# Key and value projections from split fp16 operands, x1 in three buffers, reciprocals a tick earlier

## The chip, the cores and the metric

The kernel runs on one core of a Trainium2 chip. The metric is the device time of one execution in microseconds, the median of several runs. The profile is of one execution of its own.

## The reference

Thirty-two batches of 256 tokens of width 256 go through one gated cross-attention layer and one gated mixture of experts:

```python
x = x + tanh(g_xattn[0]) * xattn(layernorm(x), ctx, ctx, Wq, bq, Wk, bk, Wv, bv, Wo, bo)
x = x + tanh(g_ffn[0]) * ffn(layernorm(x), router_w, wg, wu, wd)

def xattn(query, key, value, ...):          # 16 heads of 16
    q, k, v = heads(query @ Wq + bq), heads(key @ Wk + bk), heads(value @ Wv + bv)
    weights = softmax(q @ k.T / sqrt(16))
    return merge(weights @ v) @ Wo + bo
```

`ffn` sends every token to 2 of 8 experts with a capacity of 1280 tokens each. All data are fp32. The change lies in `k` and `v` and around them.

## The kernel before

The program has two stages. `attention` handles one batch per step in a software pipeline over five batches; `experts` follows, with routing and the expert products, whose operands are already split into a high and a low fp16 part (three products for one).

In `attention` every engine runs its own function `step(i, r, turn)`, called by `run` for i from -1 to 36, with a hardware loop over the steady steps; r is i modulo the three buffers. Engines keep to the written order and meet through semaphores only. A step has eight ticks `t`, one for two heads. At step i the queries and keys of batch i are projected, scores and their maxima are taken for batch i-1 (`scores`, the value projection), exponentials and their products with the values for batch i-2 (`key_scores`, `p_v`), softmax sums and reciprocals for batch i-3, the output projection and x1 for batch i-4, and the second norm's rows and the router for batch i-5.

TensorE's order in a step: every tick begins with `key_scores(t)` (L547), then `scores(t)` (L532). Then comes, by tick: 0, transposed maxima and `p_v(3)`; 1, the key projection (L590, `wk_sb` by `cT`); 2, `p_v(0)` and transposes of `zr`; 3, the value projection (L605, `cT` by `wv_sb`); 4, maxima and `p_v(1)`; 5, the router (L619) and the output projection (L628); 6, `p_v(2)` and transposes of `z`; 7, the query projection of the next batch (L643). All four projections share one PSUM bank `ps_p`, so each waits until the one before it has been read out (`p_out`). There is one buffer of `ps_s` and one of `ps_k`: `scores(t)` waits for VectorE's maximum of tick t-1 (L879), `key_scores(t)` for ScalarE's exponential of tick t-1 (L718).

ScalarE, besides the exponentials, reads out biased queries and keys (L699, `q32`, `k32`), copies `u` (L746) and the transposed tiles `z2T`, `zT` (L708), and issues the DMAs of the softmax sums (L733, `rsum<-u`, tick 2, ahead of the biased keys). VectorE, besides the maxima, casts `qh` and `kh`, takes row statistics, adds the value bias in tick 4 (L899, `va`), makes x1 in tick 6 (L912, from the output projection in `ps_p` and `xb`; TensorE's query projection waits for it), and right behind it the reciprocals `rec` (L920). GpSimd forms the low parts `ql` (L447), `kl` (L471), then `xb` (L480), and multiplies `an` (L456).

`x1` is one buffer: L912 waits until the previous batch's x1 is stored (`x1_out`) and normed (`z2_done`). SP issues nearly all DMAs in one fixed queue. The head-stacked fp16 parts of queries and keys (`qa`, `ka`) are written by its DMAs; the last of a step are `ka<-kl` (L310), and `scores(0)` of the next step waits for them.

Of the kernel before, what the change touches and what calls it, by code (L numbers as in the profile page):

```python
# [19 lines left out]
P = 128  # L20
# [42 lines left out]
ROUTE_STEP = B + 2  # L63
GROUPS = ((0, TC * (ROUTE_STEP - LAG_E)), (TC * (ROUTE_STEP - LAG_E), T))
# [54 lines left out]
def attention(nc, dram, wsel, wts, ident, raw):  # L119
# [4 lines left out]
    with ExitStack() as es:  # L124
# [14 lines left out]
        rt_sb = sb("rt_sb", [P, KC, E])  # L139
        bq_raw = sb("bq_raw", [P, KC])  # L140
# [24 lines left out]
        cT = sb("cT", [P, NBUF, KC, S])  # L165
        q32 = sb("q32", [P, KC, S])
# [10 lines left out]
        va = sb("va", [P, NBUF, TC, KC, HM, 2 * HD])  # L177
# [12 lines left out]
        x1 = sb("x1", [P, TC, D])  # L190
# [31 lines left out]
        gate_ready = sem("gate_ready")  # L222
        waited = sem("waited")
# [7 lines left out]
        c_in = [sem(f"c_in{n}") for n in range(NBUF)]  # L231
        st1_done = sem("st1_done")
# [63 lines left out]
        def _(sp):  # L296
            sp.dma_start(xt[:, 0, :, :], token_rows(x, 0, D)).then_inc(x_in[0], 16)
            for dst, src in ((wq_sb, dram["wq"]), (wk_sb, dram["wk"]), (wv_sb, dram["wv"]), (wo_sb, dram["wo"]),
                             (rt_sb, dram["router"])):
                sp.dma_start(dst[:], src.rearrange("(c p) n -> p c n", p=P)).then_inc(const_in, 16)  # L300
# [11 lines left out]
            def step(i, r, turn):  # L312
# [27 lines left out]
                if active(i, -1):  # L340

                    if due(i - 1):
                        sp.wait_ge(p_mm, uses(i - 1, P_USES, P_V) + 1)
                    alone(sp)
                    sp.dma_start(cT[:, (r + 1) % NBUF, :, :], token_rows(ctx_t, i + 1, S)).then_inc(c_in[(r + 1) % NBUF], 16)
# [18 lines left out]
                if active(i, LAG_E):  # L364
# [4 lines left out]
                    sp.dma_start(token_rows(out, b, D), x1[:]).then_inc(x1_out, 16)  # L369
# [3 lines left out]
                if active(i, 0):  # L373

                    sp.wait_ge(kl_done, i + 1)
                    alone(sp)
                    stack(ka[r], 2, kl, k_stack)
                if active(i, LAG_D - 1):
# [5 lines left out]
                if active(i, LAG_C + 1):  # L384
# [3 lines left out]
                    sp.wait_ge(rec_done, b + 1)  # L388
                    alone(sp)
                    if due(b):  # L390
                        sp.wait_ge(rb_in, 16 * b)
                    alone(sp)
                    sp.dma_start(rinv.rearrange("(p n) -> p n", p=P), rec[:]).then_inc(rec_out, 16)
# [19 lines left out]
        def _(pool):  # L413
# [10 lines left out]
            for g in range(2):  # L424
                nc.gpsimd.memset(va[:, :, :, g, :, HD * (1 - g):HD * (2 - g)], 1.0).then_inc(const_pool, 1)
# [70 lines left out]
        def _(pe):  # L496
            pe.wait_ge(const_pool, POOL_CONSTS)
            pe.wait_ge(const_in, N_CONST)

            def transposes(src):  # L500
# [7 lines left out]
            def step(i, r, turn):  # L508
# [43 lines left out]
                def p_v(g, b, rr):  # L552
# [5 lines left out]
                    for c in range(TC):  # L558
                        for j in range(4):
                            s = 4 * g + j  # L560
                            last = nc.tensor.matmul(ps_v[g // 2][32 * j:32 * j + 32, (g % 2) * S:(g % 2 + 1) * S],  # L561
                                                    va[:, rr, c, g % 2, value_slot(s), :], pT[:, (s // 2) % NPT, s % 2, c, :],
# [11 lines left out]
                for t in range(PAIRS_B):  # L574
# [25 lines left out]
                    if t == 3 and active(i, LAG_B):  # L600

                        free(p_out, P_USES, P_V)
                        for c in range(TC):
                            for kc in range(KC):
                                last = nc.tensor.matmul(ps_p[:, c * D:(c + 1) * D], cT[:, rB, kc, c * P:(c + 1) * P],  # L605
                                                        wv_sb[:, kc, :], start=(kc == 0), stop=(kc == KC - 1))
# [43 lines left out]
        def _(act):  # L650
            act.wait_ge(const_in, N_CONST)
            nc.scalar.activation(g_tanh[:], g_raw[:], ACT.Tanh).then_inc(gate_ready, 1)
            act.wait_ge(const_dve, DVE_CONSTS)
# [6 lines left out]
            def step(i, r, turn):  # L660
                bC, bE = i - LAG_C, i - LAG_E
                rE, _ = lagged(r, turn, LAG_E)
                r1 = (r + 1) % NBUF
# [11 lines left out]
                def normed_again(b):  # L675
# [4 lines left out]
                    for c in range(TC):  # L680
                        last = nc.scalar.activation(zr[rE][:, c, :], x1[:, c, :], ACT.Identity, bias=sh2[:, c:c + 1],
# [974 lines left out]
```

## Time and profile before

| | us |
|---|---|
| median of 3 runs | 1494.22 (1488.73 to 1495.89) |
| the profiled execution | 1488.54 |
| its span, first to last instruction | 1486.8 |
| TensorE busy in the span | 1304.6 (88%) |
| VectorE busy | 917.5 (62%) |
| ScalarE busy | 695.3 (47%) |
| GpSimd busy | 472.0 (32%) |

Until about 660 us all engines are at work in the attention stage; around 700 to 800 us come routing and the lists of tokens, with TensorE nearly idle; from 800 us on the experts' products fill TensorE. Matmuls are pipelined and the ends of their records are modelled, so durations of neighbouring matmuls overlap; how long a block takes is read from the start of its first record to the start of the next block. In the trace an fp32 matmul of the program stands as two records. Idle time in brackets behind a row is that of the engine just before the instruction, with what ended it.

### The profile page before, as it was taken

The page shows a single profiled execution, that of the slowest core. Times are in us where ns is not written, and L with a number is a line of the kernel's source. Part 1 is how long each engine was busy: PE and PEld are TensorE (multiplying, and loading weights), DVE is VectorE, ACT ScalarE, POOL GpSimd, SP SyncE. Part 2 cuts the span into 40 slices and gives each one's busy share as a digit, 9 for nine tenths or more (in the row PEclk, how much of TensorE's full clock was granted, in tenths as well). Part 3 has the DMA queues.
Part 4 walks back from the last instruction along what each step waited for, and adds up shares of the span by engine and source line. Part 5 has one row for each costly group of instructions (what it writes and reads, how often), then busy time and mean ns, then how long its engine had stood idle before and what let it go on. Part 6 is the DMA issues. An engine that isn't in the chain of part 4 may idle for free.

```text
span 1486.8 us, 33672 instructions
## 1 busy us (share of the span) xinstructions
PE 1304.6 (88%) x12245; PEld 989.7 (67%) x12245; DVE 917.5 (62%) x1571; ACT 695.3 (47%) x1128; POOL 472.0 (32%) x581
## 2 busy tenths in 40 slices
PE   3899999999999999975124999999999999999995
PEld 2455555666656656533013889898888889898884
DVE  1676676777767767744676757476655757476342
ACT  1476766777767777752201433343333433343231
POOL 4133333333333333312101233333333333233322
PEclk9999999999999999986556999999999999999998
DMA  3244444444444444434300223223331323212211
GB/s 99 74 114 119 124 123 135 135 130 133 133 121 136 136 127 122 113 106 132 96 28 22 80 62 90 66 58 90 61 94 31 87 61 93 62 30 34 41 23 22
DMA packets 157545, 131.76 MB, mean 89 GB/s; under 512 B 33792, under 2 KB 144256, under 8 KB 157440
## 3 DMA queue, kind: packets, MB, share of 16 engines
q1 hardware_dynamic: 140928, 108.20, 25.6%
q0 software_dynamic: 15360, 21.31, 8.8%
q8 instruction: 74, 1.21, 0.3%
q10 hardware_dynamic: 1152, 0.79, 0.2%
q14 instruction: 31, 0.25, 0.1%
HBM read 71.64 MB, written 28.97 MB: 68 GB/s over the span
## 4 chain that ended last, share of the span: by engine, by line
PE 44%; DVE 4%; DMA 1%; issue 1%; POOL 0%; ACT 0%; POOLq 0%; DVEq 0%; PEldq 0%
PE ps_g L1298 14%; PE ps_u L1298 14%; PE ps_y L1312 14%; DVE junk L1418 2%; PE ps_z L1282 1%; DMA out_rows<-y,sidx 1%; PE ps_i L1265 1%; DVE hot L1506 1%; DVE cand L1441 0%; DVE inc L1436 0%; DVE wl L1430 0%; PE ps_i L1232 0%; DMA wflat<-wsel 0%; DMA got<-rows,gidx 0%; DMA wall<-wflat 0%
## 5 line engine op out<-in xcount | busy, mean ns | idle before, releaser
L879 DVE TENSOR_REDUCE mx<-ps_s 128x4 f32<-128x1024 f32 x256 | 311.5, 1217 | 145.5 <-PE ps_s L532 144.8
L718 ACT ACTIVATE pT<-ps_k 128x1024 f32<-128x1024 f32 x256 | 260.6, 1018 | 106.3 <-PE ps_k L547 106.2
L1387 ACT ACTIVATE sg<-ps_g 128x512 f32<-128x512 f32 x160 | 95.5, 597 | 402.3 <-PE ps_u L1298 402.3
L1575 DVE SCALAR_TENSOR_TENSOR hs<-ps_u,sg 128x512 f32<-128x512 f32 x160 | 109.5, 688 | 260.7 <-ACT sg L1387 260.7
L1203 POOL DMA_INDIRECT out_rows<-y,sidx x80 | 135.3, 1692 | 419.7 <-DVE y L1561 205.6
L1298 PE MATMUL ps_g<-zh,wh 128*128 128x256 f16 x640 | 174.9, 273 | 5.1 <-issue 2.1
L1312 PE MATMUL ps_y<-wh,hh 128*128 128x256 f16 x640 | 174.5, 273 | 2.8 <-DVE hl L1552 2.8
L1298 PE MATMUL ps_g<-zh,wl 128*128 128x256 f16 x640 | 175.0, 273 | 0.0
L1298 PE MATMUL ps_g<-zl,wh 128*128 128x256 f16 x640 | 174.9, 273 | 0.0
L1298 PE MATMUL ps_u<-zh,wh 128*128 128x256 f16 x640 | 174.6, 273 | 0.0
L1298 PE MATMUL ps_u<-zl,wh 128*128 128x256 f16 x640 | 174.5, 273 | 0.0
L1298 PE MATMUL ps_u<-zh,wl 128*128 128x256 f16 x640 | 174.5, 273 | 0.0
L1312 PE MATMUL ps_y<-wh,hl 128*128 128x256 f16 x640 | 174.4, 273 | 0.0
L1312 PE MATMUL ps_y<-wl,hh 128*128 128x256 f16 x640 | 174.4, 273 | 0.0
L561 PE MATMUL ps_v<-pT,va 128*32 128x256 f32 x2048 | 139.7, 391 | 1.1 <-ACT pT L718 1.1
L1187 POOL DMA_INDIRECT got<-rows,gidx x80 | 89.6, 1120 | 114.3 <-DVE sidx L1523 75.1
L547 PE MATMUL ps_k<-qa,ka 49*128 49x256 f16 x1024 | 101.8, 278 | 11.7 <-ACT pT L718 10.7
L1552 DVE TENSOR_TENSOR hl<-hs,hh 128x512 f16<-128x512 f32 x160 | 109.4, 684 | 2.3
L485 POOL TENSOR_TENSOR ve<-mv,eps_sb 128x2 f32<-128x2 f32 x32 | 6.2, 194 | 321.1 <-DVE mv L931 321.1
L1376 ACT CAST hh<-hs 128x512 f16<-128x512 f32 x160 | 98.0, 613 | 20.8 <-DVE hs L1575 20.7
L532 PE MATMUL ps_s<-ka,qa 48*128 48x256 f16 x1024 | 98.8, 270 | 8.6 <-DVE mx L879 5.8
L547 PEld LDWEIGHTS ps_k<-qa,ka 49*128 49x128 f16 x1024 | 29.4, 94 | 95.9 <-issue 49.1
(175 smaller groups left out, 2397.5 us busy)
## 6 DMA issues: line engine op xcount, KB each, us to landing
xt<-in_x SPq DMA_DIRECT2D x32, 256.0 KB, 4.4
cT<-in_ctx SPq DMA_DIRECT2D x32, 256.0 KB, 2.8
qa<-qh SPq DMA_DIRECT2D x128, 64.0 KB, 3.0
ka<-kh SPq DMA_DIRECT2D x128, 64.0 KB, 2.5
xr<-in_x SPq DMA_DIRECT2D x32, 256.0 KB, 2.8
rb<-rinv SPq DMA_DIRECT2D x32, 256.0 KB
out_rows<-x SPq DMA_DIRECT2D x32, 256.0 KB, 2.3
rows<-zr SPq DMA_DIRECT2D x32, 256.0 KB, 2.5
```

What stands on the lines that cost most here:

```text
L532: last = nc.tensor.matmul(ps_s[:, a * 512 + c * S:a * 512 + (c + 1) * S], qa[rB][lo:lo + KROWS, t, c * P:(c + 1) * P], ka[rB][lo:lo + KROW ...
L547: last = nc.tensor.matmul(ps_k[:, a * 512 + c * S:a * 512 + (c + 1) * S], ka[rC][lo:lo + KROWS + 1, t, c * P:(c + 1) * P], qa[rC][lo:lo + ...
L561: last = nc.tensor.matmul(ps_v[g // 2][32 * j:32 * j + 32, (g % 2) * S:(g % 2 + 1) * S], va[:, rr, c, g % 2, value_slot(s), :], pT[:, (s / ...
L718: nc.scalar.activation(pT[:, t % NPT, :, :, :].rearrange("p a c q -> p (a c q)"), ps_k[:], ACT.Exp, scale=SM_SCALE / M_SCALE).then_inc(p_d ...
L879: nc.vector.tensor_reduce(mx[:, t // 4, :, :, t % 4].rearrange("p c a -> p a c"), ps_s[:].rearrange("p (a c k) -> p a c k", a=KC, c=TC), A ...
L1203: nc.gpsimd.indirect_dma_start(out=out_rows, out_offset=bass.IndirectOffsetOnAxis(ap=sidx[ep][:, t:t + 1], axis=0), in_=y[par][:, c, :], i ...
L1298: last = nc.tensor.matmul(bank[:, h * CS:(h + 1) * CS], w[:, a:a + P], zz[:, c, :], start=(k == 0), stop=(k == len(terms) - 1))
L1312: last = nc.tensor.matmul(ps_y[par][:, c * D:(c + 1) * D], hx[:, f, c * P:(c + 1) * P], w[:, a:a + D], start=(k == 0), stop=(k == len(term ...
L1376: nc.scalar.copy(hh[par][:, 2 * m:2 * m + 2, :], hs[m % 2][:]).then_inc(hh_done, 1)
L1387: nc.scalar.activation(sg[m % 2][:], ps_g[m % 2][:].rearrange("p (c q) -> p c q", c=2), ACT.Silu, scale=1.0 / (Z_SCALE * W_SCALE)).then_in ...
L1552: nc.vector.tensor_tensor(hl[par][:, 2 * m:2 * m + 2, :], hs[m % 2][:], hh[par][:, 2 * m:2 * m + 2, :], ALU.subtract).then_inc(hl_done, 1)
L1575: nc.vector.scalar_tensor_tensor(out=hs[m % 2][:], in0=ps_u[m % 2][:].rearrange("p (c q) -> p c q", c=2), scalar=H_SCALE / (Z_SCALE * W_SC ...
```

## The change

The weights of keys and values are split once, at the start, into fp16 parts (`wkh`, `wkl`, `wvh`, `wvl`, scaled by 64). The context of each batch is split once, a step ahead of its use: ScalarE writes `ch` (scaled by 16) in tick 1, VectorE `cl` in tick 3. Each fp32 product of the two projections becomes three fp16 ones (high by high, high by low, low by high), and the scale of 1024 is taken out where the biased keys and `va` are made. The context is loaded two steps ahead instead of one. `x1` has three buffers, so its maker waits for a store of three batches ago. The reciprocals move from tick 6, behind x1, to tick 5, and SP issues the store of `rinv` ahead of the load of `xr`. `va` changes its layout.

```diff
             sp.dma_start(xt[:, 0, :, :], token_rows(x, 0, D)).then_inc(x_in[0], 16)
+            sp.dma_start(cT[:, 0, :, :], token_rows(ctx_t, 0, S)).then_inc(c_in[0], 16)
...
+            def terms(high, low, act_high, act_low):
+                return ((high, act_high), (high, act_low), (low, act_high))
...
                     if t == 1 and active(i, 0):
-                        pe.wait_ge(c_in[r], 16 * (turn + 1))
+                        if not due(i):
+                            pe.wait_ge(split_low, 2)
+                        pe.wait_ge(cl_done, i + 1)
...
-                                last = nc.tensor.matmul(ps_p[:, m * S:(m + 1) * S], wk_sb[:, c, m * P:(m + 1) * P],
-                                                        cT[:, r, c, :], start=(c == 0), stop=(c == KC - 1))
+                                for n, (w, v) in enumerate(terms(wkh, wkl, ch[r], cl[r])):
+                                    last = nc.tensor.matmul(ps_p[:, m * S:(m + 1) * S], w[:, c, m * P:(m + 1) * P],
+                                                            v[:, c, :], start=(c == 0 and n == 0),
+                                                            stop=(c == KC - 1 and n == 2))
...
+            for high, full in ((wkh, wk_sb), (wvh, wv_sb)):
+                nc.scalar.activation(high[:], full[:], ACT.Copy, scale=PW_SCALE).then_inc(split_high, 1)
...
+                    if t == 1 and active(i, -1):
+                        act.wait_ge(c_in[r1], 16 * (turn1 + 1))
+                        if active(i, 0) and due(i - 1):
+                            act.wait_ge(p_mm, uses(i - 1, P_USES, P_V) + 1)
+                        nc.scalar.activation(ch[r1][:], cT[:, r1, :, :], ACT.Copy, scale=PA_SCALE).then_inc(ch_done, 1)
...
+            dve.wait_ge(split_high, 2)
+            for low, high, full in ((wkl, wkh, wk_sb), (wvl, wvh, wv_sb)):
+                nc.vector.scalar_tensor_tensor(out=low[:], in0=full[:], scalar=PW_SCALE, in1=high[:], op0=ALU.mult,
+                                               op1=ALU.subtract).then_inc(split_low, 1)
...
+                    if t == 3 and active(i, -1):
+                        dve.wait_ge(ch_done, i + 2)
+                        nc.vector.scalar_tensor_tensor(out=cl[r1][:], in0=cT[:, r1, :, :], scalar=PA_SCALE, in1=ch[r1][:],
+                                                       op0=ALU.mult, op1=ALU.subtract).then_inc(cl_done, 1)
...
-                        if due(bD):
-                            dve.wait_ge(x1_out, 16 * bD)
-                            dve.wait_ge(z2_done, bD)
-                        nc.vector.scalar_tensor_tensor(out=x1[:], in0=ps_p[:].rearrange("p (c n) -> p c n", c=TC),
+                        if due(bD - 2):
+                            dve.wait_ge(x1_out, 16 * (bD - 2))
+                            dve.wait_ge(z2_done, bD - 2)
+                        nc.vector.scalar_tensor_tensor(out=x1[rD][:], in0=ps_p[:].rearrange("p (c n) -> p c n", c=TC),
...
-                    if t == 6 and active(i, LAG_C + 1):
+                    if t == 5 and active(i, LAG_C + 1):
```

TensorE, tick 3 of a steady step, before: the scores of the tick, the value projection, and the opening of tick 4.

```order
L532 MATMUL ps_s<-ka,qa 128x256 [waits mx_done]
L532 MATMUL ps_s<-ka,qa 128x256 x3
L605 MATMUL ps_p<-wv_sb,cT 128x256 [waits p_out]
L605 MATMUL ps_p<-wv_sb,cT 128x256 x3
L547 MATMUL ps_k<-qa,ka 128x256 [waits p_done,m_stack1]
```

The same place after (the last three rows stand four times):

```order
L554 MATMUL ps_s<-ka,qa 128x256 [waits mx_done]
L554 MATMUL ps_s<-ka,qa 128x256 x3
L632 MATMUL ps_p<-wvh,ch 128x256 [waits p_out]
L632 MATMUL ps_p<-wvl,ch 128x256
L632 MATMUL ps_p<-wvh,cl 128x256
```

Four products became twelve; the waits at the block's start are the same.

VectorE, from the cast of the keys in tick 2 to x1 and the maximum of tick 7, before:

```order
L893 CAST kh<-k 128x512
L879 TENSOR_REDUCE mx<-ps_s 128x2x2 x2
L899 TENSOR_TENSOR va<-ps_p,bv_sb 128x2x8x16 x2
L879 TENSOR_REDUCE mx<-ps_s 128x2x2 x2
L912 SCALAR_TENSOR_TENSOR x<-ps_p,g_tanh,xb 128x512
L920 RECIPROCAL rec<-den 128x32
L879 TENSOR_REDUCE mx<-ps_s 128x2x2
```

and after, where the rows on registers set buffer addresses:

```order
L932 CAST kh<-k 128x512
L913 REGISTER_ALU
L918 TENSOR_REDUCE mx<-ps_s 128x2x2
L935 SCALAR_TENSOR_TENSOR cl<-cT,ch 128x512
L913 REGISTER_ALU
L917 ISA
L918 TENSOR_REDUCE mx<-ps_s 128x2x2
L938 REGISTER_ALU
L942 SCALAR_TENSOR_TENSOR va<-ps_p,bv_sb 128x16x16 x2
L913 REGISTER_ALU
L918 TENSOR_REDUCE mx<-ps_s 128x2x2
L961 REGISTER_ALU
```

`cl` stands between the maxima of ticks 3 and 4; `rec` has left its place behind x1 and follows the maximum of tick 5.

SP, the end of a steady step before, from the low parts of the keys to the first loads of the next step:

```order
L310 DMA ka<-kl 16x8x256 x2
L383 DMA xr<-in_x 128x2x256
L393 DMA rinv<-rec 128x32
L396 DMA rb<-rinv 128x1x512
```

and after:

```order
L324 DMA ka<-kl 16x8x256 x2
L401 DMA rinv<-rec 128x32
L407 DMA xr<-in_x 128x2x256
L414 DMA rb<-rinv 128x1x512
```

`rinv` now stands ahead of `xr`; what comes before `ka<-kl` is in the order it had.

## Rows read from the trace of the kernel before

**Rows 1.** Stretch 400 to 500 us: PE, PEld, DVE, ACT, POOL busy, clock, DMA, GB/s.

```profile
400.00:500.00 100.00, 96.98 (x924) 60.41 (x917) 70.92 (x114) 71.00 (x118) 36.22 (x60) 1.00 0.49 133
```

**Rows 2.** Timeline of TensorE, one steady step: start us, us, engine, line, what.

```profile
403.79 0.39 PE L547 MATMUL ps_k<-qa,ka 49*128 49x256 f16 x4
...
406.24 1.99 PE L590 MATMUL ps_p<-cT,wk_sb 128*128 128x256 f32 x8
...
408.16 0.11 PEld L547 LDWEIGHTS ps_k<-qa,ka 49*128 49x128 f16 x4 [0.33 <-ACT pT L718]
...
410.88 1.59 PEld L605 LDWEIGHTS ps_p<-wv_sb,cT 128*128 128x128 f32 x8 [0.25 <-ACT k L699]
...
412.81 0.39 PE L547 MATMUL ps_k<-qa,ka 49*128 49x256 f16 x4
...
414.90 0.38 PE L532 MATMUL ps_s<-ka,qa 48*128 48x256 f16 x4
```

**Rows 3.** Timeline of ScalarE in the same step, ticks 1 to 4.

```profile
406.77 1.00 ACT L718 ACTIVATE pT<-ps_k 128x1024 f32<-128x1024 f32 x1
...
407.67 0.56 ACT L746 COPY u<-ps_v 128x512 f32<-128x512 f32 x1
...
408.60 1.02 ACT L718 ACTIVATE pT<-ps_k 128x1024 f32<-128x1024 f32 x1 [0.37 <-PE ps_k L547]
408.68 1.14 ACTq L733 DMA_DIRECT2D rsum<-u  x2
...
409.99 0.84 ACT L699 ACTIVATE k<-ps_p,bk_sb 128x256 f32<-128x256 f32 x2 [0.37 <-issue]
...
413.32 1.02 ACT L718 ACTIVATE pT<-ps_k 128x1024 f32<-128x1024 f32 x1 [1.09 <-PE ps_k L547]
```

**Rows 4.** Timeline of VectorE and GpSimd, ticks 3 and 4.

```profile
411.20 1.22 DVE L879 TENSOR_REDUCE mx<-ps_s 128x4 f32<-128x1024 f32 x1
411.37 1.16 POOL L471 TENSOR_TENSOR kl<-k,kh 128x512 f16<-128x512 f32 x1
...
412.49 1.27 POOL L480 TENSOR_TENSOR xb<-xr,bo_g 128x512 f32<-128x512 f32 x1
...
413.56 1.23 DVE L879 TENSOR_REDUCE mx<-ps_s 128x4 f32<-128x1024 f32 x1 [1.14 <-PE ps_s L532]
```

**Rows 5.** Timeline of tick 7 and the opening of the next step.

```profile
420.27 0.59 ACT L708 COPY zT<-ps_x 128x512 f32<-128x512 f32 x1 [0.78 <-PE ps_x L504]
...
420.62 0.75 DVE L912 SCALAR_TENSOR_TENSOR x<-ps_p,g_tanh,xb 128x512 f32<-128x512 f32 x1 [0.70 <-DMA out_rows<-x]
...
421.42 1.99 PE L643 MATMUL ps_p<-zT,wq_sb 128*128 128x256 f32 x8 [0.65 <-DVE x L912]
...
423.35 0.39 PE L547 MATMUL ps_k<-qa,ka 49*128 49x256 f16 x4
```

**Rows 6.** Timeline of TensorE in the experts, fp16 products of 128x256.

```profile
900.48 0.27 PE L1298 MATMUL ps_u<-zh,wh 128*128 128x256 f16 x1
...
901.78 0.35 PE L1265 MATMUL ps_i<-rhs,hot 128*128 128x20 f16 x8
```

**Rows 7.** Groups of instructions by line, 1000 to 1480 us: busy us, mean ns.

```profile
L1376 ACT CAST hh<-hs 128x512 f16<-128x512 f32 x114 | 69.9, 613 | 15.1 <-DVE hs L1575 15.0
...
L1410 DVE SCALAR_TENSOR_TENSOR wl<-raw,wh 128x2048 f16<-128x2048 f32 x14 | 32.0, 2283 | 0.0
```

**Rows 8.** Waits in 200 to 500 us: total us, times, longest.

```profile
PE ps_p L643 <- DVE x L912: 8.1, 13, 1.3
```

**Rows 9.** SP issues ka<-kl (timeline); landing of L310's DMAs, 200 to 500 us.

```profile
419.39 1.23 SPq L310 DMA_DIRECT2D ka<-kl  x2
...
DMA to landing us min/median/max: 2.4/2.6/3.9
```

**Rows 10.** Start-up: VectorE's bo_g (timeline), GpSimd's memsets (by source line).

```profile
10.52 2.02 DVE L784 TENSOR_SCALAR bo_g<-bo_sb,g_tanh 128x256 f32<-128x256 f32 x1
...
L461 POOL MEMSET ka<- x6: 1796/1798/1838, 3.2 to 12.4; 32x2048 f16 x6
```

More of the change, by code:

```diff
@@ L63 @@
 ROUTE_STEP = B + 2
+PW_SCALE = 64.0
+PA_SCALE = 16.0
+P_SCALE = PW_SCALE * PA_SCALE
 GROUPS = ((0, TC * (ROUTE_STEP - LAG_E)), (TC * (ROUTE_STEP - LAG_E), T))
@@ L139, in attention @@
         rt_sb = sb("rt_sb", [P, KC, E])
+        wkh = sb("wkh", [P, KC, D], F16)
+        wkl = sb("wkl", [P, KC, D], F16)
+        wvh = sb("wvh", [P, KC, D], F16)
+        wvl = sb("wvl", [P, KC, D], F16)
         bq_raw = sb("bq_raw", [P, KC])
@@ L165, in attention @@
         cT = sb("cT", [P, NBUF, KC, S])
+        ch = [sb(f"ch{n}", [P, KC, S], F16) for n in range(NBUF)]
+        cl = [sb(f"cl{n}", [P, KC, S], F16) for n in range(NBUF)]
         q32 = sb("q32", [P, KC, S])
@@ L189, in attention @@
         an = sb("an", [P, KC, S])
-        x1 = sb("x1", [P, TC, D])
+        x1 = [sb(f"x1_{n}", [P, TC, D]) for n in range(NBUF)]
         st2 = sb("st2", [P, TC, 6])
@@ L377, in step @@
                     stack(ka[r], 2, kl, k_stack)
+                if active(i, LAG_C + 1):
+                    b = i - LAG_C - 1
+                    rr, _ = lagged(r, turn, LAG_C + 1)
+                    sp.wait_ge(rec_done, b + 1)
+                    alone(sp)
+                    if due(b):
+                        sp.wait_ge(rb_in, 16 * b)
+                    alone(sp)
+                    sp.dma_start(rinv.rearrange("(p n) -> p n", p=P), rec[:]).then_inc(rec_out, 16)
                 if active(i, LAG_D - 1):
@@ L424, in _ @@
             for g in range(2):
-                nc.gpsimd.memset(va[:, :, :, g, :, HD * (1 - g):HD * (2 - g)], 1.0).then_inc(const_pool, 1)
+                nc.gpsimd.memset(va[:, :, g, :, :, HD * (1 - g):HD * (2 - g)], 1.0).then_inc(const_pool, 1)
             pool.wait_ge(const_pool, POOL_CONSTS)
@@ L604, in step @@
                             for kc in range(KC):
-                                last = nc.tensor.matmul(ps_p[:, c * D:(c + 1) * D], cT[:, rB, kc, c * P:(c + 1) * P],
-                                                        wv_sb[:, kc, :], start=(kc == 0), stop=(kc == KC - 1))
+                                for n, (v, w) in enumerate(terms(ch[rB], cl[rB], wvh, wvl)):
+                                    last = nc.tensor.matmul(ps_p[:, c * D:(c + 1) * D], v[:, kc, c * P:(c + 1) * P],
+                                                            w[:, kc, :], start=(kc == 0 and n == 0),
+                                                            stop=(kc == KC - 1 and n == 2))
                         last.then_inc(p_mm, 1)
@@ L680, in normed_again @@
                     for c in range(TC):
-                        last = nc.scalar.activation(zr[rE][:, c, :], x1[:, c, :], ACT.Identity, bias=sh2[:, c:c + 1],
+                        last = nc.scalar.activation(zr[rE][:, c, :], x1[rE][:, c, :], ACT.Identity, bias=sh2[:, c:c + 1],
                                                     scale=rs2[:, c:c + 1])
@@ L691, in max_out, with biased @@
                                          scale=1.0 / M_SCALE).then_inc(x_out, 1)
-                def biased(n, dst, bias, reused):
+                def biased(n, dst, bias, reused, scale):
                     act.wait_ge(p_mm, n + 1)
@@ L710, in step @@
                 if active(i, 0):
-                    biased(uses(i - 1, P_USES, P_Q), q32, bq_sb, ql_done)
+                    biased(uses(i - 1, P_USES, P_Q), q32, bq_sb, ql_done, QK_SCALE)
                 for t in range(PAIRS_B):
@@ L898, in step @@
                         for g in range(2):
[L899 to L903 removed]
+                            last = nc.vector.scalar_tensor_tensor(
+                                out=va[:, rB, g, :, :, HD * g:HD * (g + 1)],
+                                in0=ps_p[:].rearrange("p (c g h d) -> p c g h d", c=TC, g=2, h=HM)[:, :, g],
+                                scalar=1.0 / P_SCALE,
+                                in1=bv_sb[:].rearrange("p (g h d) -> p g h d", g=2, h=HM)[:, g].unsqueeze(1)
+                                .to_broadcast([P, TC, HM, HD]), op0=ALU.mult, op1=ALU.add)
                         last.then_inc(p_out, 1)
@@ L923, in step @@
                         for c in range(TC):
-                            last = nc.vector.bn_stats(st2[:, c, :], x1[:, c, :])
+                            last = nc.vector.bn_stats(st2[:, c, :], x1[rD][:, c, :])
                         last.then_inc(x1_done, 1)
```

37 lines of the change are left out of this document (15 added, 22 removed).

## Prediction

> **What bounds the kernel now.** I read the page first, then the table of stretches, then one steady step of the attention loop in order of time, engine by engine, and last the waits. The attention stage takes about the first 660 us of the span; only this stage is touched, and the expert stage serves here as a price list. In 400 to 500 us the clock is granted in full, TensorE counts 97 of 100 us busy, VectorE 71 and ScalarE 71 [rows 1]. TensorE is thus the first suspect, but its busy time has overlapping, modelled ends, so I followed its queue. I call tick t the part of a step that opens with key_scores(t). In the step from 403.79 to 423.35 (19.56 us) TensorE works from block to block with three stops that matter here [rows 2, 5]: before tick 2 it waits for ScalarE's exp of tick 1 (0.33 us, part of it the drain of the block before), before the value projection for ScalarE's biased keys (0.25), and before the query projection 0.65 us for x1 of VectorE, which itself had waited 0.70 us for the store of the previous x1 [rows 5]. So the bound is TensorE's own order, and in ticks 1 to 3 ScalarE runs right beside it: exp(1), u, exp(2), two DMA issues, biased keys, exp(3), with hardly a gap [rows 3].
>
> **The projections on TensorE.** Four fp32 products per projection (the order shows four; the trace records each as two) take from 406.24 to the next block at 408.16, 1.93 us, and the value projection the same, 410.88 to 412.81 [rows 2]: 0.48 us a product. Twelve fp16 products of 128x256 stand in the expert stage from 900.48 to 901.78, 1.30 us, 0.108 us each, with a new weight load every time [rows 6]. Twelve for four is what the change does, so a projection falls from 1.93 to 1.31 us: 0.62 us each, 1.24 us of TensorE per step. Reading the eight records as eight products would give 0.24 us for one, and three fp16 ones (0.33) would lose; the order forbids that reading.
> The Trainium skill, page "FP8 and Floating Point Precision", section "TensorE Precision Notes", counts four passes for a true fp32 product. By four passes at the fp16 price a projection would be 1.74 us and the gain 0.43; the 0.48 us per product of the trace decides, and the difference is overhead beyond four passes.
>
> **Key projection, tick 1: mostly swallowed.** It now ends at 407.55 instead of 408.17, but key_scores(2) also needs exp(1), which ends at 407.77 [rows 3]. Tick 2 opens at 407.83 instead of 408.17: 0.34 of 0.62 gained. Then ScalarE gets the new high part of the context after u: the cast of 128x512 fp32 to fp16 from SBUF costs 0.613 us [rows 7]. u ends at 408.23, the cast at 408.74, exp(2) starts at 408.65 instead of 408.60; the cast fills a gap of 0.37 us and costs 0.05. The DMA issues and the biased keys follow in the same queue, 0.05 later (410.88 instead of 410.83), and the value projection waits for them: it starts at 410.93, later than before. All that the key projection saved is gone by here.
>
> **Value projection, tick 3: gained in full.** 410.93 plus 1.31 is 412.24; tick 4 opened at 412.81. That is 0.57 us to the good, and exp(4) follows it (412.75; its queue is free from 412.28).
>
> **The low part on VectorE.** It is a subtraction with two SBUF inputs; the same form at 128x2048 takes 2.28 us in the expert stage [rows 7], so 0.15 plus 0.53, 0.68 us for 128x512. It comes after the maximum of tick 3 (ends 412.47) and before that of tick 4. VectorE stood idle for 1.14 us at this place [rows 4], and alone it would end at 413.07. But GpSimd is then in its own subtraction kl (411.37 to 412.53, now 0.05 later), followed at once by xb [rows 4]. In the start-up the small scaling bo_g took 2.02 us, from 10.52 to 12.54, in the midst of GpSimd's six memsets of 1.80 us [rows 10]: VectorE can be held for one whole GpSimd instruction. I take it that it is held until 412.58: it ends at 413.26, the maximum of tick 4 runs 413.18 to 414.41, and scores(5), which TensorE would reach at 414.33, slips by 0.15. Of the 0.57, 0.42 stays.
> The Trainium skill, "SBUF — State Buffer", says of the port pair that both engines share that a VectorE instruction with two SBUF inputs contends with a GpSimd one that reads SBUF, and the loser "fully blocks". By it the 0.15 us is paid; without it, not; bo_g's 2.02 us speaks for blocking, though it has one tensor input and met a memset.
>
> **x1 in three buffers.** The store no longer holds x1. TensorE by itself could have begun the query projection at 421.42 - 0.65 = 420.77; with 0.42 gained that is 420.35. x1 starts when the maximum of tick 6 is done: it was ready at 420.62 - 0.70 = 419.92 and is now at 419.50, ending at 420.25. What is late next is ScalarE's copy zT: it ended at 420.86 [rows 5], 420.44 now, so the projection starts at 420.50 instead of 421.42. The step saves 0.92 us. This step's wait of 0.65 was above the average: 8.1 us in the 15.4 steps of 300 us is 0.53 a step [rows 8]. So the average step saves 0.92 - 0.65 + 0.53 = 0.80 us.
>
> **Small edits.** The reciprocals (0.34 us) leave the gap behind x1 and stand behind the maximum of tick 5, ahead of tick 6; their input (16 KB, loaded by SP ahead of the four copies of u) must then be there a tick earlier; if it comes late it holds VectorE between the maxima of ticks 5 and 6. As TensorE has its longest tick there, I take 0, between -0.1 and +0.1 a step. On SP the rinv store is moved ahead of the xr load, so that the load's issue (0.4 us) lies in the wait for rinv's landing; rb comes earlier, and its user, an, is needed only in tick 5. The cT load is moved two batches ahead behind a wait long fulfilled; nothing queues behind it. The value bias becomes a scaled add of the same size from the same PSUM bank. All that costs nothing on the path.
>
> **Start and end.** Ahead of the first step stand two splits: high parts on ScalarE, 2 x 0.61 us, hidden under bo_g, which ends at 12.54 [rows 10], and low parts on VectorE, 2 x 0.68 us, not hidden, ahead of the first statistics; also 256 KB of context are loaded before the weights. I take 2 us, between 0.5 and 4. Steps 0 to 4 have no x1 wait; their projections are shorter (ten of them, at most 0.62 each). I take 2.5 us gained, between 0 and 6.
>
> **Sum.** Steps 5 to 31, 27 of them: 27 x 0.80 = 21.6. With -2.5 and +2 that is 22.1 us, on the profiled execution 1488.5 to 1466.4, on the median of the runs (1494.2, which is 5.7 above the profiled one) 1472. The experts' 830 us stay.
>
> **Rivals.** (1) *Nothing blocks VectorE*, because its input pair is served beside GpSimd: 0.95 us a step, 25.6 + 0.5, 1468. The rest of the sum stands. Chance 0.20. (2) *The SP queue becomes the bound.* Its last transfers of a step, ka<-kl, are issued at 419.39 and 419.98 and land 2.6 us later, 422.6 [rows 9]; scores(0) of the next step needs them, and would now be reached at 422.43 + 0.23 = 422.66 instead of 423.58. Nearly a microsecond of slack is used up. SP's chain starts at ScalarE's rsum issues, so it does not shorten. If landings stretch to the 3.9 us that is seen at most [rows 9], or the chain slips with ScalarE, a step saves only some 0.5: 13.5 + 0.5, 1480. Against it: lateness below 0.3 us is hidden, as tick 1 ends in a wait for ScalarE. Chance 0.15. (3) *Slower: GpSimd gets both instructions in first.* xb starts before kl has ended, without a gap [rows 4]; if the low part waits for xb too (to 413.81), it ends at 414.49, the maximum of tick 4 at 415.64 and scores(5) starts at 415.70 instead of 414.90. The query projection then starts at about 421.72 instead of 421.42: 0.30 us lost a step, 0.44 on the average one, 12 us in all, 1506. It decides from a hold of about 1.0 us. Against it: bo_g was let in after one memset. Chance 0.09. (4) *It does nothing:* ScalarE, which is full in ticks 0 to 3, is the real bound and the gain of tick 3 is lost to waits for exp(4) and z: within 4 us, 1491. Against it: ScalarE idles 1.09 us before exp(4) [rows 3]. Chance 0.08. The forecast has 0.48.
>
> **From these the numbers.** The range covers the forecast, rivals 1 and 2, the bounds of start and fill (-6 to +4) and the spread of the runs before (1488.7 to 1495.9): 1462 to 1484. About 0.5% (7.5 us) is what a measurement of this kernel can tell from none. Faster by more: forecast, rivals 1 and most of 2, 0.83; within: rival 4 and the weak end of 2, 0.09; slower 0.08.
>
> **What would show it.** In the profile after, steady step about 18.7 us; projections of 24 records in 2.6 us for both; value projection no earlier against its step's opening than before (7.1 us); no wait of x1 for its store; the low part at about 1.0 us where it meets kl, 0.68 if rival 1 holds, over 1.8 in rival 3; TensorE's scores(0) waiting for ka<-kl under rival 2. The forecast fails if fp16 products after fp32 blocks cost more than 0.11 us.

## The result and the profile after

The changed kernel takes 1445.17 us (median of 4 runs, 1443.47 to 1448.47) against 1494.9 before in the same session; the ratio is 0.968 with a 95% interval of 0.965 to 0.971. The medians are 49.7 us apart, the ratio gives 48; 22 were forecast, and the time lies outside the range. The profiled execution has 1446.4 us, its span 1444.6.

The page of the kernel after, its span and the engines' busy times:

```profile
span 1444.6 us, 34285 instructions
...
PE 1279.6 (89%) x12501; PEld 965.9 (67%) x12501; DVE 938.0 (65%) x1605; ACT 710.2 (49%) x1162; POOL 483.8 (33%) x581
```

Its stretch from 400 to 500 us, columns as in [rows 1]:

```profile
400.00:500.00 100.00, 97.93 (x1028) 60.14 (x1028) 78.38 (x128) 78.44 (x134) 42.72 (x69) 1.00 0.49 139
```

TensorE shows 97.9 of 100 us busy, 97.0 before [rows 1], although a step has become shorter by more than a microsecond: matmul busy time does not tell how much of it is queueing.

One steady step after, TensorE, timeline (answers to [rows 2, 5]; the step opens at 383.69, the next at 402.22):

```profile
383.69 0.39 PE L569 MATMUL ps_k<-qa,ka 49*128 49x256 f16 x4
...
386.15 0.28 PE L615 MATMUL ps_p<-ch,wkh 128*128 128x256 f16 x1
...
387.73 0.39 PE L569 MATMUL ps_k<-qa,ka 49*128 49x256 f16 x4
...
390.41 0.10 PEld L632 LDWEIGHTS ps_p<-wvh,ch 128*128 128x128 f16 x1 [0.23 <-ACT k L729]
...
391.83 0.39 PE L569 MATMUL ps_k<-qa,ka 49*128 49x256 f16 x4
...
394.20 0.11 PEld L554 LDWEIGHTS ps_s<-ka,qa 48*128 48x128 f16 x4 [0.40 <-DVE mx L918]
...
400.30 1.99 PE L671 MATMUL ps_p<-zT,wq_sb 128*128 128x256 f32 x8 [0.21 <-ACT zT L738]
...
402.22 0.39 PE L569 MATMUL ps_k<-qa,ka 49*128 49x256 f16 x4
```

The key projection starts 2.46 us into the step, as before (2.45), and tick 2 opens at 4.04 (4.37 before). The value projection starts at 6.72 where it stood at 7.09 [rows 2]; TensorE still stands idle for 0.23 us before it, waiting for the biased keys, which are earlier themselves. scores(5) begins at 10.51 (11.11 before) and the query projection at 16.61 (17.63 [rows 5]). Twelve fp16 products and what follows up to the next opening take 1.58 us in tick 1 and 1.42 in tick 3, 1.93 before; in tick 1 a wait for exp(1) is among it.

ScalarE in ticks 1 and 2 (answers to [rows 3]):

```profile
387.58 0.56 ACT L776 COPY u<-ps_v 128x512 f32<-128x512 f32 x1
...
388.05 0.62 ACT L782 ACTIVATE ch<-cT 128x512 f16<-128x512 f32 x1
388.24 0.56 ACTq L763 DMA_DIRECT2D rsum<-u  x1
...
388.58 1.00 ACT L748 ACTIVATE pT<-ps_k 128x1024 f32<-128x1024 f32 x1
...
388.83 0.52 ACTq L763 DMA_DIRECT2D rsum<-u  x1
...
389.52 0.84 ACT L729 ACTIVATE k<-ps_p,bk_sb 128x256 f32<-128x256 f32 x2
```

The sums' DMAs are issued at 4.55 and 5.14 us of the step; before the first was at 4.89 [rows 3]. The first now stands ahead of exp(2) in time, behind it in the program. exp(2) itself starts at 4.89, 0.08 later than before, but the biased keys, which have to wait for the two issues, follow at 5.83 instead of 6.20.

GpSimd, VectorE and ScalarE in ticks 3, 4 and 7 (answers to [rows 4, 5]):

```profile
391.30 1.16 POOL L489 TENSOR_TENSOR kl<-k,kh 128x512 f16<-128x512 f32 x1
...
391.87 1.14 DVE L935 SCALAR_TENSOR_TENSOR cl<-cT,ch 128x512 f16<-128x512 f32 x1
...
392.42 1.73 POOL L498 TENSOR_TENSOR xb<-xr,bo_g 128x512 f32<-128x512 f32 x1
...
392.93 1.21 DVE L918 TENSOR_REDUCE mx<-ps_s 128x4 f32<-128x1024 f32 x1
...
399.14 0.74 DVE L956 SCALAR_TENSOR_TENSOR x<-ps_p,g_tanh,xb 128x512 f32<-128x512 f32 x1
...
399.58 0.59 ACT L738 COPY zT<-ps_x 128x512 f32<-128x512 f32 x1 [0.78 <-PE ps_x L526]
```

In this step cl starts 0.59 us before kl ends and takes 1.14 us. A step later, the usual case:

```profile
409.50 1.16 POOL L489 TENSOR_TENSOR kl<-k,kh 128x512 f16<-128x512 f32 x1 [0.86 <-DVE kh L932]
...
410.47 0.73 DVE L935 SCALAR_TENSOR_TENSOR cl<-cT,ch 128x512 f16<-128x512 f32 x1
...
410.62 1.73 POOL L498 TENSOR_TENSOR xb<-xr,bo_g 128x512 f32<-128x512 f32 x1
```

Here cl starts 0.19 us before kl's end and takes 0.73 us, the median of its 32. Both end 0.55 us after kl does. So do, to 0.01 us, all cl that start more than 0.1 us before kl's end, 27 of the 32: cl is held until kl is over, then goes on. Its longest is 1.16 us, so xb does not hold it; xb is held in its turn and takes 1.73 us for 1.27 before, in the usual step too. In two steps cl started first, took 0.68, and kl took 1.54 and 1.62 instead of 1.16. In the step at 391.87 the maximum of tick 4 is late by the hold, and scores(5) waits for it in the TensorE rows above (0.40 in brackets). Over 105 to 600 us such waits (total us, times, longest) are few, since usually there is little left of kl when cl comes:

```profile
PEld ps_s L554 <- DVE mx L918: 2.2, 7, 0.5
```

That is less than 0.1 us a step. x1 has no wait in brackets; the query projection waits 0.21 us for zT.

**Where the 42.2 us between the two spans lie.** The opening of tick 0 of step 5 and of step 32, first in the kernel before, then after:

```profile
105.55 0.39 PE L547 MATMUL ps_k<-qa,ka 49*128 49x256 f16 x4
...
636.87 0.39 PE L547 MATMUL ps_k<-qa,ka 49*128 49x256 f16 x4 [0.82 <-ACT pT L718]
```

```profile
105.86 0.39 PE L569 MATMUL ps_k<-qa,ka 49*128 49x256 f16 x4
...
601.44 0.39 PE L569 MATMUL ps_k<-qa,ka 49*128 49x256 f16 x4 [0.82 <-ACT pT L748]
```

From step 5 to 31 (called the loop from here) it took 531.3 us before and 495.6 after: 35.7 less, 1.32 a step (19.68 to 18.36). The start costs 2.4 us in these two profiles (key_scores of step 2 opens at 52.96 and 55.34), steps 2 to 4 give 2.1. How long the eight ticks of these 27 steps are, in the mean, opening to opening of key_scores (worked out from the matmul records of the traces, us):

| kernel | 0 | 1 | 2 | 3 | 4 | 5 | 6 | 7 | step |
|---|---|---|---|---|---|---|---|---|---|
| before | 1.96 | 2.47 | 2.13 | 2.50 | 1.86 | 3.36 | 2.11 | 3.29 | 19.68 |
| after | 2.11 | 2.07 | 2.13 | 1.98 | 1.86 | 3.41 | 2.11 | 2.68 | 18.36 |

The key projection's tick gives 0.40, the value projection's 0.52, the query projection's, which waited for x1, 0.61; ticks 0 and 5 take back 0.20. Tick 2 is no longer than before, so what tick 1 gains is not lost there. From the opening of step 32 to the last router logits (the tail) 77.7 us became 69.4, another 8.3. A second profile of the changed kernel (changed_again) has a loop of 496.2 and a tail of 71.2, so the tail gives 6.5 to 8.3. Routing and experts differ by 1.5, against the change. The medians lie 49.7 us apart and the spans 42.2, since the profiled execution of before is 6.4 below the median of 1494.9 and that of after 1.2 above its own.

Near the end of the stage, where no maxima are left, before:

```profile
681.10 1.00 ACTq L733 DMA_DIRECT2D rsum<-u  x2
...
690.38 0.75 DVE L912 SCALAR_TENSOR_TENSOR x<-ps_p,g_tanh,xb 128x512 f32<-128x512 f32 x1 [12.63 <-DMA out_rows<-x]
691.05 0.34 DVE L920 RECIPROCAL rec<-den 128x32 f32<-128x32 f32 x1
...
693.10 0.67 SPq L396 DMA_DIRECT2D rb<-rinv  x1
...
697.00 1.27 POOL L456 TENSOR_TENSOR an<-u,rb 128x512 f32<-128x512 f32 x1 [3.17 <-issue]
```

and after:

```profile
642.35 1.01 ACTq L763 DMA_DIRECT2D rsum<-u  x2
...
646.35 0.35 DVE L964 RECIPROCAL rec<-den 128x32 f32<-128x32 f32 x1 [7.04 <-DMA den<-rsum]
647.07 0.75 DVE L956 SCALAR_TENSOR_TENSOR x<-ps_p,g_tanh,xb 128x512 f32<-128x512 f32 x1 [0.38 <-PE ps_p L656]
...
650.89 0.65 SPq L414 DMA_DIRECT2D rb<-rinv  x1
...
655.00 1.27 POOL L474 TENSOR_TENSOR an<-u,rb 128x512 f32<-128x512 f32 x1 [4.55 <-issue]
```

Before, the reciprocals stood behind an x1 that waited for the previous store, so from the sums' issue to an passed 15.9 us; after, 12.7.

### The profile page after: what moved, and what is told of

Same layout as the page of the kernel before. It is cut to its first block, busy times and chain, and to the rows that moved or that the text cites. A ratio compares the mean times of both kernels' runs of the same rounds, so it can differ in the third digit from the quotient of the medians.

```text
span 1444.6 us, 34285 instructions
## 1 busy us (share of the span) xinstructions
PE 1279.6 (89%) x12501; PEld 965.9 (67%) x12501; DVE 938.0 (65%) x1605; ACT 710.2 (49%) x1162; POOL 483.8 (33%) x581
## 4 chain that ended last, share of the span: by engine, by line
PE 46%; DVE 4%; DMA 1%; issue 1%; ACT 0%; POOL 0%; DVEq 0%; POOLq 0%; PEldq 0%
PE ps_g L1342 15%; PE ps_y L1356 15%; PE ps_u L1342 15%; DVE junk L1462 2%; PE ps_z L1326 1%; PE ps_i L1309 1%; DVE hot L1550 1%; DVE cand L1485 0%; DVE inc L1480 0%; DVE wl L1474 0%; DMA out_rows<-y,sidx 0%; PE ps_i L1276 0%; DMA wflat<-wsel 0%; DMA got<-rows,gidx 0%; DMA wall<-wflat 0%
```

## The experiments

All ratios are to the kernel before, run beside it on the same chip; different rows can be from different chips, on which the kernel before took 1489.6 to 1495.5 us. With P for the split projections (with the split, the earlier load of the context and the new layout of `va`), X for three x1 buffers, R for reciprocals in tick 5 together with rinv ahead of xr on SP:

| kernel | ratio (95%) | loop, steps 5 to 31, us | tail, us |
|---|---|---|---|
| before | 1 | 531.3 | 77.7 |
| P (p_only) | 0.997 (0.994 to 0.999) | 530.3 | 77.9 |
| X (b_x1_three) | 0.993 (0.991 to 0.995) | 531.8 | 74.4 |
| R (b_rec_early) | 0.989 (0.984 to 0.994) | 521.2 | 73.9 |
| X R (b_x1_rec) | 0.986 (0.984 to 0.988) | 517.4 | 70.8 |
| P X (p_x1) | 0.989 (0.986 to 0.993) | 522.5 | 74.7 |
| P R (a_x1_single) | 0.983 (0.977 to 0.988) | 512.5 | 75.7 |
| P X R (the change) | 0.968 (0.965 to 0.971) | 495.6 | 69.4 |
| the change, reciprocals in tick 6 (a_rec_late) | 0.968 (0.963 to 0.973) | 496.3 | 73.1 |
| before, reciprocals in tick 5 alone (b_rec_t5) | 1.001 (0.999 to 1.003) | 531.5 | 73.0 |
| before, rinv ahead of xr alone (b_sp_order) | 0.997 (0.994 to 0.999) | 524.0 | 78.5 |

Loop and tail are of one profiled execution each, and single profiles of a kernel differ by several us in early steps. The one of X, 1490.6 us, is the longest of ten (median 1485.8), that of the kernel before, 1488.5, lies below its median, so loop and tail show X smaller than the ratio does.

**Each part undone or done alone.** a_x1_single is the changed kernel with

```diff
-        x1 = [sb(f"x1_{n}", [P, TC, D]) for n in range(NBUF)]
+        x1 = [sb("x1_0", [P, TC, D])] * NBUF
...
-                        if due(bD - 2):
-                            dve.wait_ge(x1_out, 16 * (bD - 2))
-                            dve.wait_ge(z2_done, bD - 2)
+                        if due(bD):
+                            dve.wait_ge(x1_out, 16 * bD)
+                            dve.wait_ge(z2_done, bD)
```

> The changed kernel with x1 in one buffer again. Theory A (the store of x1 holds its maker in every step, and in steps 5 to 9 for longer than the prediction priced): in the changed kernel's steady step x1 would start at 15.2 us from the step's opening and the store lands at 16.0, so the query projection slips by some 0.4 us a step and 11 us in the loop, plus 1 to 2 in the last steps: 12 us slower than the changed kernel, 1457. Rival B (with the shorter projections the step is bound elsewhere and x1's buffers hardly count): 0 to 3 us slower.

Measured 1469.6 us, 24 more than the changed kernel's 1445.2: twice what the theory priced. The wait of the query projection for x1 (total, times, longest, in 105 to 600 us):

```profile
PE ps_p L671 <- DVE x L956: 24.9, 26, 2.0
```

That is 0.96 us a step, not the 0.4 expected: store and x1 are tied into one loop, and with less other work in the step the store lands later against it.

a_rec_late changes one line of the changed kernel:

```diff
-                    if t == 5 and active(i, LAG_C + 1):
+                    if t == 6 and active(i, LAG_C + 1):
```

> The changed kernel with the reciprocals behind x1 in tick 6 again, SP's order kept. Theory A (they matter only in the last steps, where no maxima are left and the chain rsum, den, rec, rinv, rb, an is bare): loop the same within 1 us, last steps 2 to 4 us longer, 1448. Rival B (the move does nothing anywhere): 1445. Rival C (it matters in every step, through VectorE's maximum of tick 7): over 5 us slower.

1447.4 us, a ratio that can't be told from the change's. The loop is the same; the profile's tail is 3.7 us longer, 1.9 against changed_again. By itself this seemed to settle the reciprocals as a small matter.

b_x1_three puts the three x1 buffers alone into the kernel before, by the same lines of the diff of the change:

> The kernel before with x1 in three buffers and nothing else. Theory A (the stops of the query projection for x1 add up to 19.2 us of TensorE idle between 105 and 640 us, of which some 3 come back as waits for zT): 16 to 19 us faster than before, 1477. Rival B (the price of the prediction, 0.53 less what zT takes, 0.2 a step): 5 to 9 us faster, 1487.

1485.8 us, 0.7% faster, between both theories. In the profiled execution, the longest of its ten, the loop is no shorter at all: tick 7 fell from 3.29 to 2.68 us in the mean and tick 0 rose from 1.96 to 2.56. The stop for x1 is gone, another has come; that kernel's waits, 105 to 600 us, of TensorE and of SP's queue:

```profile
PE ps_s L532 <- DMA ka<-kl: 11.1, 12, 1.6
```

```profile
SPq L293 <- DMA rinv<-rec: 48.8, 25, 2.4
SPq L293 <- DMA rsum<-u: 29.6, 21, 2.6
```

No wait of SP for qh is among them: it comes late to the issues of qh (median 3.89 us into the step, 2.54 before), has no time in hand, and its last transfers hold scores(0), where they land a median of 0.2 us ahead of it (1.2 before). SP's queue has become the bound, and 1.95 us a step of it is the wait for rinv's landing.

b_rec_early puts the reciprocals in tick 5 and the order of SP alone into the kernel before:

```diff
+                    sp.dma_start(rinv.rearrange("(p n) -> p n", p=P), rec[:]).then_inc(rec_out, 16)
                 if active(i, LAG_D - 1):
...
                     sp.dma_start(xr[:], token_rows(x, b, D)).then_inc(xr_in, 16)
-                    sp.dma_start(rinv.rearrange("(p n) -> p n", p=P), rec[:]).then_inc(rec_out, 16)
...
-                    if t == 6 and active(i, LAG_C + 1):
+                    if t == 5 and active(i, LAG_C + 1):
```

> The kernel before with the reciprocals in tick 5 and the rinv store ahead of the xr load, nothing else. Theory A (it shortens the last steps alone, where the reciprocals stood behind an x1 that waited for a store): 3 us faster, 1491. Rival B (nothing): 0. Rival C (rb earlier and SP's queue less held up shorten every step): over 6 us faster.

1479.7 us, 1.1% faster, though TensorE has nothing less to do. Its ticks are those of before but for the last, 2.93 us instead of 3.29. SP's waits in this kernel, 105 to 600 us:

```profile
SPq L293 <- DVE qh L889: 41.5, 26, 2.2
SPq L293 <- DMA rinv<-rec: 15.8, 26, 0.9
SPq L293 <- DMA rsum<-u: 13.2, 23, 0.7
```

and in the kernel before:

```profile
SPq L293 <- DMA rinv<-rec: 40.6, 26, 1.9
SPq L293 <- DMA rsum<-u: 19.2, 22, 1.5
SPq L293 <- DVE qh L886: 9.6, 19, 2.4
SPq L293 <- DVE rec L920: 8.9, 25, 0.6
```

The wait for rinv's landing fell from 40.6 to 15.8 us, the one for the reciprocals vanished, and SP now waits 41.5 us for qh: it has time in hand. So its first load of the step, xt, goes out 1.2 us earlier (0.38 us into it instead of 1.58), the den load follows 0.2 us earlier (8.11 for 8.29; the round trip of the sums is shorter, probably since the xt load no longer runs beside it, which was not tested), and the store of x1 is issued at 13.97 instead of 14.37. x1 waits 10.3 us for that store in 105 to 600 us, 18.9 before. The median step is 19.17 us, 19.66 before.

**Do the parts add up?** b_x1_rec has X and R on the kernel before:

> The kernel before with x1 in three buffers, reciprocals in tick 5 and rinv ahead of xr; projections still fp32. Theory A (parts add up): 20 to 22 us faster than before, 1473; then the projections and their split account for the other 27. Rival B (x1 and reciprocals only pay together with the shorter projections): under 10 us faster.

1468.7 us, 21 faster, as expected in sum, though not by the expected shares. p_only and p_x1 keep the projections and take R back, the first X too:

> The changed kernel with x1 in one buffer, the reciprocals in tick 6 and the xr load ahead of the rinv store again: the projections and the split are what is left of the change. Theory S (before the change the step is one loop through ScalarE's rsum issues, SP's queue, the store of x1, x1 and the query projection; the shorter key projection brings rsum forward by 0.35 us and with it the whole loop): the step falls by 0.35 to 0.45 us, 10 to 13 us faster than before, 1483. Rival A (each part brings its own sum; what the other two did not bring is the projections'): 25 us or more faster, 1468.

1484.9 us, 0.3% faster, less still than the 10 to 13 expected. Ticks 1 and 3 are 0.89 us shorter in the mean, as in the changed kernel; tick 7 is 0.64 longer (3.93), ticks 0 and 5 together 0.20. The wait of the query projection for x1, 105 to 600 us, before:

```profile
PE ps_p L643 <- DVE x L912: 17.9, 22, 1.9
```

and in p_only:

```profile
PE ps_p L667 <- DVE x L952: 29.7, 25, 3.9
```

> The changed kernel with the reciprocals in tick 6 and the xr load ahead of the rinv store again: projections, split and three buffers. Theory S (without the earlier rinv SP's queue is full and its ka<-kl holds scores(0) in every step, as in the kernel before with three buffers alone; only the 0.35 to 0.45 us of rsum come off): 20 us faster than before, 1475, ka<-kl landing 0.1 to 0.2 us ahead of scores(0) in all steps. Rival (the reciprocals' part is worth only what a_rec_late showed, 2 us): 1447.

1475.1 us, where 1475 stood in the expectation of the theory of SP's queue and 1447 in the rival's. The wait of scores(0) for ka<-kl, same stretch:

```profile
PE ps_s L550 <- DMA ka<-kl: 19.3, 19, 2.3
```

Its tick 0 takes 2.94 us, the changed kernel's 2.11, and tick 4 2.13 for 1.86. So on this pair R is worth 30 us (1475.1 to 1445.2), though a_rec_late showed 2. p_x1 and a_rec_late differ in SP's order only. SP's waits in the changed kernel, 105 to 600 us:

```profile
SPq L306 <- DVE qh L925: 22.0, 25, 1.6
SPq L306 <- DMA rinv<-rec: 17.1, 27, 1.2
SPq L306 <- DMA rsum<-u: 5.9, 7, 1.1
```

It waits for qh 0.8 us a step: more in hand than the kernel before had, with a step that is 1.3 us shorter.

**Which half of R?** On the kernel before, once the tick alone, once SP's order alone:

> The kernel before with the reciprocals in tick 5, SP's order as it was. Theory S (SP waits about 0.3 us a step for the reciprocals, but rinv still stands behind the xr issue): about half of what both edits brought, 6 to 9 us faster. Rival (the gain of b_rec_early is VectorE's, the 0.34 us taken out ahead of the maximum of tick 7): all of it, 13 us or more.

> The kernel before with the rinv store ahead of the xr load, the reciprocals still in tick 6. Theory S (SP then waits for the reciprocals ahead of both, and the xr issue falls into the wait for rinv's landing): 0 to 4 us faster. Rival (the order on SP alone is what counts): 13 us or more faster.

1490.5 us, nothing (ratio 1.001), where the theory said 6 to 9 faster, and 1484.7 (0.997), at the edge of what can be told. In the tick alone SP's wait for rec (8.9 us before) is gone, but its wait for rinv's landing is 47.8 us for 40.6. In the order alone the reciprocals that stand behind a waiting x1 hold SP, as its waits show:

```profile
SPq L293 <- DVE rec L923: 25.4, 25, 1.3
```

Even so the order alone gives 7.3 of R's 10.1 us of loop in the profiles, with a median step of 19.18 us for R's 19.17, and the tick alone gives only a shorter tail (73.0 for 77.7). The ratios of the two halves add up to less than R's 1.1%, but R was measured on another chip than they were, so whether the halves need each other is not settled. In the changed kernel x1 waits for nothing, and with the reciprocals in tick 6 (a_rec_late) SP waits for them only 2.4 us: there the tick counts for little, and SP's order makes up nearly all of R (1475.1 to 1447.4 us).

**Is it the cast or the earlier tick that brings the sums' DMAs forward?** b_cast adds to the kernel before, behind u in tick 1,

```diff
+                    if t == 1 and active(i, 0):
+                        nc.scalar.activation(spare16[:], wk_sb[:], ACT.Copy, scale=1.0)
```

> The kernel before with one more cast of 128x512 on ScalarE behind u in tick 1, its result unused. Theory A (the sums' DMAs are issued as soon as key_scores(2) lets exp(2) into ScalarE's queue, whether or not the engine is free; the earlier opening of tick 2 is what brought them forward in the changed kernel): the issues stay at 4.98 us of the step, biased keys at 6.26, the step 0 to 0.06 longer: 0 to 2 us slower, 1496. Rival B (it is the cast that, by filling the engine, lets the queue run ahead): issues near 4.6, biased keys 0.35 earlier, 5 to 9 us faster.

1489.5 us against 1489.6, ratio 1.001 (0.999 to 1.002): the cast is free and brings nothing. The median of the first rsum issue stays at 4.98 us of the step; in p_only, with the cast and the shorter key projection, it is 4.63. ScalarE's queue takes in exp(2) when key_scores(2) allows it, and goes on to the DMAs while the engine still casts.

**What the splits cost beside the products.** a_split_3_batches leaves out casts and low parts from the fourth batch on:

> The changed kernel where only the first three batches' contexts are split and all later ones use those parts, so 29 casts and 29 low parts are left out (a part of the computation). Theory A (both lie beside other work: the cast in ScalarE's time until the DMA issues are over, the low part in VectorE's wait for tick 4): the steady step stays within 0.05 of 18.3, 0 to 2 us faster. Rival B (the price of the prediction, 0.05 + 0.15 a step): 5 us faster. Rival C (the low part's contention with GpSimd costs more than it shows): over 8 us faster.

1447.1 us (ratio 0.972, 0.970 to 0.974), not faster; the median step is 18.30 us, the changed kernel's 18.31. The waits of scores(5) for the maximum are gone there (one of 0.3 us left), and nothing is gained by it.

**Towards a faster version.** a_z_first moves p_v(2) behind the transposes of z in tick 6; a_kl_first moves ka<-kl ahead of both stores on SP; a_z_kl_first does both.

> The changed kernel with the transposes of z ahead of p_v(2) in tick 6, so that zT is copied a microsecond earlier. Theory A (what the query projection waits for after the change is ScalarE's zT, 0.2 us a step, x1 ending just before): it starts 0.25 us earlier in the step, 6 to 7 us faster than the changed kernel, 1438. Rival B (exp(7) and key_scores then move by what is won, or x1 is the next wait at once): 0 to 2 us.

> The changed kernel with ka<-kl issued ahead of the stores of x1 and of the normed rows on SP, 1.2 us earlier in its queue. Theory S (ka<-kl holds scores(0) in steps 5 to 13): there its slack rises from 0.2 to about 1 us or the steps fall to 18.3; 3 us faster than the changed kernel, 1442. Rival (those steps are long for another reason, DMA traffic or the ramp): no change, 1445.

> Both: ka<-kl ahead of the two stores, and the transposes of z ahead of p_v(2). Theory S: all steps from 5 on at 18.05 instead of 18.2 to 19.5 in steps 6 to 13; 6 us faster than with the transposes alone, 10 faster than the changed kernel, 1436. Rival: as with the transposes alone, 1442.

1442.3, 1445.0 and 1443.4 us. With z first the median step is 18.07 instead of 18.31, as expected, but most of the 7 us does not arrive in the total. kl first changes nothing: in the profile of a_kl_first, its longest execution (1452.5 us), the median slack of ka<-kl in steps 5 to 13 went from 0.2 to 0.7 us and tick 0 got 0.19 shorter, but those steps remained as long, with ticks 1, 4 and 5 longer in their place. What makes them longer than later steps is open. Run beside each other once more:

> The changed kernel unaltered, beside the next one on the same chip. Both theories: 1445 within 3, ratio to before 0.968 to 0.971.

> The changed kernel with the transposes of z ahead of p_v(2), once more. Theory A (the query projection starts 0.25 us earlier in each of 27 steps, part of it lost in the steps in which SP's transfers are late): ratio to the changed kernel's time 0.996 to 0.998, 3 to 6 us. Rival B: no difference that can be told.

1445.2 and 1443.7, ratios 0.968 (0.966 to 0.971) and 0.966 (0.963 to 0.969): the order with z first is not shown to be faster.

## Why the prediction was wrong, step by step

Against the forecast's 0.80 us a step the ticks of the profiles give 1.33. Ticks 1 to 3 give 0.92 where the forecast had 0.57, tick 7 gives 0.61 for 0.38, ticks 4 and 5 lose 0.05 where 0.15 was forecast, and tick 0 loses 0.15 where the forecast had no loss. The terms of the sum that failed are thus the key projection, counted as swallowed, and x1, sized too small; the end of the stage was not in the sum at all. That these gains reach the time at all hangs on SP's order, which was called free.

- **Price of a projection: right.** 12 fp16 products at 0.109 us spacing; a block 1.3 us for 1.93. The counting of two records per fp32 product held.
- **"All that the key projection saved is gone by here": wrong.** The prediction let the DMA issues follow the start of exp(2) on the engine, 0.05 later than before. They follow its entry into the queue, which the key projection's 0.33 us bring forward: rsum at 4.63 us of the step for 4.97, biased keys 0.37 earlier, and the value projection with them. Tick 1 gives 0.40 us in the mean and tick 2 takes nothing back: 11 us in 27 steps, forecast at none. b_cast shows that the cast does not bring the issues forward.
- **Value projection gained in full: right**; tick 3 gives 0.52 in the mean where 0.57 stood, and the cast's 0.05 is nothing.
- **The low part held by kl until kl ends: right; the price of 0.15 us: too high.** In 27 of 32 batches cl ends 0.55 us after kl, where the working had 0.68. But scores(5) waits for the maximum only 7 times in some 27 steps, 2.2 us in all, and leaving cl out gains nothing (a_split_3_batches). So Rival 1 (nothing blocks VectorE) has the nearer price and the wrong mechanism. The Trainium skill, page "SBUF — State Buffer", section "Who interferes with whom", has a VectorE instruction with two SBUF inputs and a GpSimd one which reads SBUF exclude each other. The trace agrees both ways round: cl waits out kl, and kl (1.62 us for 1.16) and xb (1.73 for 1.27) wait where cl is first. Rival 3 (held for xb too) is refuted by the longest cl, 1.16 us; by its own numbers it would also lose 0.42 and not 0.44 a step.
- **"Small edits" at 0: the step that failed in its reasoning; one of them, taken back, costs a microsecond a step.** SP's order was taken as free, while rival 2, the queue as the next bound, got 0.15. The runs show them to be one thing: without the new order rival 2 comes true (p_x1: 1475 us, where 1480 was given), with it TensorE's tick 0 rises by 0.15 only. The prediction had "the load's issue lies in the wait for rinv's landing" and did not add up SP's queue: waits of 40.6 us for rinv, 19.2 for rsum, 8.9 for rec and only 9.6 for qh in 105 to 600 us of before, and the last is its time in hand, 9.6 us in 25 steps or 0.4 a step. On the kernel before R gives 10 us of loop by itself, where 0.1 a step, 2.7 us, was the bound.
- **x1 in three buffers: 0.38 of the 0.80 a step, 0.61 measured.** It was sized by the waits in 200 to 500 us [rows 8], 0.53 a step, and ended by zT. Over 105 to 600 us they are 17.9 us in 25 steps, 0.71; in 105 to 210 us alone 7.7 us in five. And the wait is no fixed price: it grows to 0.96 us or more as soon as TensorE is faster (a_x1_single, p_only), which is why undoing it costs 24 us and doing it alone brings 10 (b_x1_three).
- **The end of the stage** was not priced at all: 8.3 us in the two profiles. The start was (2 forecast, 2.4 measured), steps 0 to 4 too (2.5 forecast, 2.1 measured from step 2 to 4). That these two agree is partly luck: step 2 opens at 51.9 to 54.7 us in the seven profiles without the split and at 53.2 to 55.7 in the eleven with it, so the start's cost is not told from one pair. So against the forecast's 22.1 us the spans show 42.2: 14.1 more in the loop, 8.3 in the tail, and 2.3 less elsewhere; the rest up to 49.7 lies in how each profiled execution stands to its median.
- **Signs and chances:** faster by more than 0.5% had 0.83. The range was too narrow below: it took its lower end from the fill and the start and allowed no edit called free to be worth something.

## What to carry to other kernels

Add up the time of every queue that issues DMAs over one period, its issues and its waits for round trips, exactly as one does for an engine: the wait that shows the time in hand (here SP for qh, 0.4 us a step) shows whether a reordering on it can be free. Several loops of nearly equal length hide each other's gains: P, X and R alone gave 0.3, 0.7 and 1.1%, together 3.2%, and taking P, X or R out of the finished kernel costs 1.8, 1.5 or 2.1% (b_x1_rec, a_x1_single, p_x1), far more than each gives alone. Taking back half of a part (a_rec_late) hid what the whole is worth. Price a wait over the whole loop, not over its calmest stretch.

## What the runs showed of the hardware

- On ScalarE's queue a DMA issue that is behind an activation in the program left while the engine was still on the instruction before that activation: rsum at 388.24, exp(2) at 388.58.
- A VectorE instruction with two SBUF inputs (cl) that started while GpSimd's kl, also with two, was running ended 0.55 us after kl, whether it had begun 0.18 or 0.61 us before kl's end; where it began first it took 0.68 and kl 1.54 and 1.62 instead of 1.16.
- An added activation of 0.6 us in ScalarE's short gap cost nothing (ratio 1.001, 0.999 to 1.002).
